# Memory attention on one core: the turn of a unit's maxima placed behind the own scores

### Which function is being tuned?

```python
def _L0_xattn_ref(queries, keys, values, wq_w, wq_b, wk_w, wk_b, wv_w, wv_b, mk, mv, wo_w, wo_b):
    # B = 4, S = 256, H = 16 heads, DK = DV = 64, MEM = 128
    q = (queries @ wq_w + wq_b).reshape(B, S, H, DK).transpose(0, 2, 1, 3)
    k_proj = keys @ wk_w + wk_b
    v_proj = values @ wv_w + wv_b
    k_ext = jnp.concatenate([k_proj, jnp.broadcast_to(mk, (B, MEM, H * DK))], axis=1)
    v_ext = jnp.concatenate([v_proj, jnp.broadcast_to(mv, (B, MEM, H * DV))], axis=1)
    ...
    scores = jnp.einsum('bhsd,bhtd->bhst', q, k) / jnp.sqrt(jnp.float32(DK))
    attn = jax.nn.softmax(scores, axis=-1)
    out = jnp.einsum('bhst,bhtd->bhsd', attn, v)
    return out.transpose(0, 2, 1, 3).reshape(B, S, H * DV) @ wo_w + wo_b
```

### Which lines change?

In the loop over the units, TensorE does the turn of the next unit's maxima after this unit's own scores, and no more ahead of them. The instructions themselves and the other engines' orders stay as they were.

```diff
             for n in range(UN + 2):
                 if n + 2 < UN:
                     row_scores(n + 2)
+                if n < UN:
+                    scores(n)
                 if n + 1 < UN:
                     turn_maxima(n + 1)
                 if n < UN:
-                    scores(n)
                     for kind, i in extras.get(n, []):
                         extra[kind](i)
                 if n >= 2:
                     values(n - 2)
```

### Where does the old version spend its time?

One profiled execution on the slowest core, in us unless ns is written; L12 is line 12 of the kernel. 1 busy time (PEld: TensorE's weight loads), 2 busy tenths in 40 slices (PEclk: granted clock), 3 DMA queues, 4 the chain that ended last, 5 costly groups with the idle time before them and its releaser, 6 DMA issues. The chain is left out here.

```text
span 897.4 us, 20916 instructions
## 1 busy us (share of the span) xinstructions
PE 687.6 (77%) x8356; PEld 523.1 (58%) x8356; DVE 629.1 (70%) x1312; ACT 489.5 (55%) x825; POOL 373.6 (42%) x316
## 2 busy tenths in 40 slices
PE   7995899999996038927797989797985389996353
PEld 2332578777775025615576987577985278775232
DVE  3896587777774953267698693797683578887676
ACT  4553687777773012214696535695533378885042
POOL 5694485555655500007497001596000285650000
PEclk9897899999999656976898999897999689998585
DMA  6564000000000000000000000000000000000000
GB/s 223 187 208 143 21 3 3 3 3 3 3 3 7 0 1 6 12 1 0 2 1 2 2 2 2 1 3 1 2 2 1 24 1 1 0 0 1 0 0 24
DMA packets 15988, 20.23 MB, mean 23 GB/s; under 512 B 3912, under 2 KB 12304, under 8 KB 15904
## 3 DMA queue, kind: packets, MB, share of 16 engines
q1 hardware_dynamic: 15472, 19.03, 6.6%
q10 hardware_dynamic: 432, 0.01, 0.0%
HBM read 18.44 MB, written 0.59 MB: 21 GB/s over the span
## 5 line engine op out<-in xcount | busy, mean ns | idle before, releaser
L672 POOL TENSOR_TENSOR probs_lo<-probs,probs_hi 128x768 f16<-128x768 f32 x64 | 105.0, 1642 | 70.6 <-ACT probs L862 63.2
L919 DVE TENSOR_REDUCE max_cols<-banks 128x2 f16<-128x768 f32 x64 | 61.5, 961 | 20.4 <-PE banks L749 20.2
L2168 POOL TENSOR_TENSOR nq_head_part<-nq_part,head_rows 128x1024 f16<-128x1024 f16 x32 | 59.9, 1893 | 32.4 <-PE banks L2205 31.3
L861 ACT ACTIVATE probs_hi<-banks 128x768 f16<-128x768 f32 x64 | 51.9, 810 | 26.3 <-PE banks L771 25.9
L2205 PE MATMUL banks<-nk_part,nq_head_part 128*128 128x256 f16 x384 | 53.4, 277 | 10.5 <-POOL nq_head_part L2168 9.5
L2281 ACT ACTIVATE n_probs<-banks,n_negmax 128x256 f32<-128x256 f32 x128 | 53.9, 474 | 13.6 <-DVE n_negmax L2329 12.9
L2334 DVE TENSOR_TENSOR n_probs_cols_part<-banks,n_probs_cols_part 128x512 f16<-128x512 f32 x64 | 44.0, 688 | 10.8 <-ACT n_probs_cols_part L2289 10.8
L862 ACT ACTIVATE probs<-banks 128x768 f32<-128x768 f32 x64 | 51.5, 805 | 0.0
L1503 POOL TENSOR_TENSOR g_diag_products<-g_probs,identity_two 128x512 f32<-128x512 f32 x32 | 40.6, 1270 | 21.1 <-ACT g_probs L1817 13.1
L2329 DVE TENSOR_REDUCE n_negmax<-banks 128x2 f32<-128x512 f32 x64 | 43.7, 683 | 7.2 <-PE banks L2205 7.0
L790 PE MATMUL banks<-values_hi,probs_hi 128*128 128x65 f16 x384 | 41.8, 194 | 6.7 <-DVE out_normal L936 3.7
(11 more groups left out here) (488 smaller groups left out, 2345.2 us busy)
## 6 DMA issues: line engine op xcount, KB each, us to landing
c_wide<-ssm_c_rows SPq DMA_DIRECT2D x8, 512.0 KB, 4.0
abs_z<-ssm_c_rows SPq DMA_DIRECT2D x4, 512.0 KB, 3.9
soft_tail<-ssm_c_rows SPq DMA_DIRECT2D x4, 512.0 KB, 3.5
x_rows<-in_x_dram SPq DMA_DIRECT2D x1, 512.0 KB, 4.4
ctx_rows<-in_ctx_dram SPq DMA_DIRECT2D x1, 512.0 KB, 5.1
mk_rows<-in_L_xattn_mk_dram SPq DMA_DIRECT2D x1, 512.0 KB, 5.8
xattn_w<-in_L_xattn_wq_w_dram SPq DMA_DIRECT2D x1, 512.0 KB, 6.3
xattn_w<-in_L_xattn_wk_w_dram SPq DMA_DIRECT2D x1, 512.0 KB, 7.1
```

The source lines that it names most:

```text
L672: nc.gpsimd.tensor_tensor(flat(e_lo[n % 3][:]), flat(e[n % 2][:]), flat(e_hi[n % 3][:]), ALU.subtract)\
L861: nc.scalar.activation(e_hi[n % 3][:], banks_of(("unit", n))[:, :, 0:KEYS], ACT.Exp, scale=DK ** -0.5)
L919: nc.vector.tensor_reduce(max_col[n % 2][:].rearrange("p (h n) -> p h n", h=2)[:, :, 0], row_banks[:, :, 0:KEYS], AX.X, ALU.max, negate=Tr ...
L2168: nc.gpsimd.tensor_tensor(qm[i][part][:], q_parts[part][:], sel[:, ds(head, 1)].broadcast_to([P, TOK]), ALU.mult).then_inc(qm_ready, 1)
```

### What were the times without the change?

| | us |
|---|---|
| time, median of 3 (lowest, highest) | 901.93 (899.02, 903.98) |
| profiled execution: its own time | 899.15 |
| its span in the profile | 897.4 |
| TensorE busy in the span | 687.6 |
| VectorE busy | 629.1 |
| ScalarE busy | 489.5 |
| GpSimd busy | 373.6 |

### What was predicted before the run?

The prediction took a TensorE-VectorE loop, not TensorE's work, to pace plain units. Terms of +13, +1.5, -4 and -1.5 us made +9 us: 910 us, between 903 and 915, with 0.72 on slower by over 0.5%.

### Faster or slower?

New time over old: 1.0188, so slower.

The changed kernel takes 918.04 us (median of 6, 916.39 to 919.92) against 901.38 for the kernel before: ratio 1.0188, 95% interval 1.0164 to 1.0212. It is slower, as forecast, but by 16.7 us and not by 9, and above the range of 903 to 915.

The account below looks back on a forecast made before the run.

Parts of the forecast that it names:

- plain units: Memory attention, units without projection or extra: about 19 rise from 1.91 to 2.6 us between row scores, +13 us.
- units with a projection: Memory attention: some 22 units with a projection alone go from 2.51 to 2.6 us, +1.5 us.
- the turn sits in a loop between TensorE and VectorE: Memory attention: the later turn delays VectorE's reduction, taking the loop from 1.91 to about 2.6 us in every unit.
- The estimate of what TensorE saves: Memory attention: one passage fewer between TensorE products over half the rows and over all, about 0.2 us a unit.
- units with value rows, turned outputs or an output keep the saving: Memory attention: about 19 units, longer than the loop anyway, keep about 0.2 us saved on TensorE, -4 us.
- the first units pay less: Start of the memory attention: the first units wait for weights and so pay less, -1.5 us.
- What the prediction held against its sum: Memory attention: some of the +9 us may be won back where longer plain units let ScalarE and GpSimd catch up.
- The strongest way to the other side: Memory attention: reduction not held up, TensorE alone pacing; all 63 units keep 0.2 us, about 889 us in total.

### Why was the prediction right in direction and too small in size?

The forecast was +9 us, to 910 us, between 903 and 915; measured were +16.7 us, 918.04 against 901.38. Its sum was +13 for plain units, +1.5 for units with a projection, -4 for units with value rows, a turn of outputs or an output, and -1.5 for the first units.

**The main cause, as predicted: the turn sits in a loop between TensorE and VectorE.** VectorE may not start the reduction of the next rough scores before the turn of the unit before has been written; the row scores behind that wait for the reduction and for the copy that follows it. The prediction read from the old profile that this loop, and not TensorE's work, paced the plain units at 1.91 us, and that putting the turn behind the own scores would make it about 2.6 us in every unit. Measured: 2.58 us in plain units. With VectorE's reduction made to wait for the own scores and TensorE's order untouched, the kernel took 923.73 us against 901.26, so the wait makes the loss. With the late turn in plain units alone, the attention grew by 11.95 us of the 15.8 that it grew in the changed kernel.

The old loop was only just the longer of the two, though. Before the change the row scores of a plain unit start 0.17 us behind the start of the last value product (213.67 to 213.84), and 0.12 us behind units with value rows, where TensorE has no wait. So TensorE's own work in a plain unit was about 1.86 us against the loop's 1.91, an estimate from these starts. A delay in the loop therefore came through in full in plain units; in units with a projection alone TensorE's own work, 2.51 us, hid all but 0.07 of it.

The turned maxima and the rough scores share PSUM banks. The Trainium skill, "PSUM — Partial Sum Buffer", section "PSUM bank collisions raise a hardware error", says to guard PSUM by bank and partition group and not by address. By that rule the reduction's wait for the turn could not just be dropped; that was not tried, and no run here shows a collision.

**The estimate of what TensorE saves, as predicted.** The prediction put about 0.2 us a unit on not having to pass between products over half the rows and over all rows. Turns of outputs went from 2.78 to 2.58 us and outputs from 4.39 to 4.18. In the changed kernel the next product over all rows starts 0.06 us behind the turn:

```profile
187.35 0.23 PE L749 MATMUL banks<-identity_h,max_cols 128*128 128x128 f16 x1
187.41 0.38 PE L718 MATMUL banks<-bv_parts,xm_64th 128*128 128x512 f16 x1
```

Before, the own scores over half the rows started 0.16 us behind it (245.63 to 245.79 us). The passage the other way costs as much: the first value product, over all rows, starts 0.15 us behind the last product over half of them (246.42 to 246.57 us), where pairs of those follow each other by 0.05. The new order has one passage less each way, about 0.1 us apiece: 0.2 us. The Trainium skill, "TensorEngine Tiling (Array Packing)", section "Key Properties", says that a change of the tiling mode drains TensorE; by that rule the passage costs time at each change, and the trace agrees with the 0.06 against 0.16 us and the 0.05 against 0.15 us.

**The step that failed: "units with value rows, turned outputs or an output keep the saving", put at -4 us, and "the first units pay less", put at -1.5.** Turns of outputs and outputs gave the expected 2.4 us. The units around the value rows did not: the second set of value rows in a sequence went from 3.59 to 4.25 us, so the sum over all such units was -1.1 us in place of -4; three plain units next to them cost 2.4 us more than the loop's 0.67 each; and the first four units, two of them with value rows, cost 2.8 us instead of paying less. The prediction followed the late copy to the next row scores only, and not to what VectorE does next in its own order. Behind the copy VectorE makes the low part of the value rows, and that sets a pair of PSUM banks free for the own scores after the next. The timeline of the changed kernel behind value rows:

```profile
191.93 0.28 DVE L927 CAST max_rows<-banks 128x128 f16<-128x128 f32 x1
192.13 1.22 DVE L948 TENSOR_TENSOR values_lo<-banks,values_hi 128x1024 f16<-128x1024 f32 x1
...
192.36 0.29 PE L737 MATMUL banks<-xqk_hi 64*128 64x256 f16 x2 [0.21 <-DVE max_rows L927]
...
193.40 0.28 PE L765 MATMUL banks<-xqk_hi 64*128 64x128 f16 x4 [0.70 <-DVE values_lo L948]
```

The values' low part comes directly behind the copy and takes 1.22 us. The row scores start 0.43 us behind the copy's start, but the own scores have to wait until 193.40, where elsewhere they follow the row scores by 0.17 us (189.78 to 189.95): about 0.87 us lost. This came in six units, 5 us in all. With the turn put back ahead of the own scores behind value rows only, the kernel took 910.62 us in place of 918.04, and the attention was 7.6 us shorter: 3.6 in these six units, 0.4 in the units behind value rows, 3.6 in the first four.

**The first units.** They hold the first two sets of value rows. From the first row scores to those of the seventh unit the kernel before took 22.7 us, the changed kernel 25.5, and the changed kernel with the turn put back behind value rows 21.9. Part of this is TensorE's clock. Windows of TensorE in the changed kernel (start and end us; length, busy us and instructions; granted clock, 1.00 being 2.4 GHz; the last two numbers are of the DMA), the second of them the second set of value rows:

```profile
97.50:99.80 2.30, 0.00 (x0) 1.00 0.01 4
99.80:102.90 3.10, 3.04 (x8) 0.59 0.00 0
```

in the kernel before:

```profile
97.80:99.60 1.80, 0.20 (x8) 1.00 0.00 0
99.60:101.50 1.90, 1.83 (x8) 1.00 0.00 0
```

and with VectorE's wait alone, TensorE's order as before:

```profile
97.70:100.10 2.40, 0.00 (x0) 1.00 0.00 0
100.10:102.00 1.90, 1.82 (x8) 1.00 0.00 0
```

TensorE had stood still for 2.45 us in the changed kernel and for 1.68 before, in both cases until the low part of the first value rows was there; then the same eight products ran mostly at the lower level, 1.2 GHz, and took 3.04 us in place of 1.83: 1.2 us. With the wait alone TensorE stood still for 2.48 us at the same place, and the eight products ran at 2.4 GHz and took 1.82 us. So the longer standstill does not by itself bring the lower clock. The interval between row scores that holds these products was 4.79 us before, 5.59 with the wait alone and 6.72 in the changed kernel: about 0.8 us of the loss there comes from the later values and about 1.1 from the clock, an estimate from three executions.

The clock in the first units also differs between executions whose order there is the same: with the late turn only in later units, those with value rows, turned outputs or an output, the first four took 16.51 us at a mean granted clock of 0.88, against 17.53 us at 0.81 in the kernel before. So about 1 us of the 2.8 lost in the first four units, and of the 3.6 won back there, is open.

**The smaller terms.** Plain units were put at +13 us; from the fifth unit on they gave +13.8: 11.4 by the loop's 0.67 in 17 units and 2.4 more in the three next to value rows. With the late turn in plain units alone these three already rose by 0.86 each, so at most 1.8 of the 2.4 is the wait for the values' low part. Units with a projection alone were put at +1.5, where 22 units from 2.51 to 2.6 would make 2.0; they gave +0.3, as one of them, 3.25 us long before, came down to 2.58, and five stayed at about 3.2. What the prediction held against its sum, that ScalarE and GpSimd might catch up, shows in that one unit only: before, TensorE waited 0.58 us in it for the low part of weights from GpSimd, and after the change no more. The strongest way to the other side, with the reduction not held up and a time of about 889 us, did not come: the reduction followed the turn by 0.33 us, and VectorE waited for it 48.9 us in all.

**Outside the attention.** The prediction put nothing on the rest of the kernel. The two spans differ by 2.9 us more than the attention does. The first projections of the next part took 7.7 us (302.9 to 310.6) against 6.3 (286.6 to 292.9), at a granted clock of 0.60 over the first 7 us against 0.80. The instructions there are the same; that accounts for 1.4 us in this pair of executions. The part behind the attention took from 631.1 to 636.7 us in the traces of the six kernels, which run the same instructions there, so the rest is within what executions differ by.

### To carry to other kernels

Before an instruction is moved on a busy engine, write down the loop that runs from it through the other engines and back, with starts and not busy shares: here TensorE was busy in 29.88 of 30 us, and yet a loop through VectorE was just as long as a plain unit, so that a delay in it came through in full. Then follow the delayed engine's own program order past the loop: all that it has queued behind the late instruction comes late too, and a buffer that it frees there may be a wait of its own. A move that saves 0.2 us can be kept where the unit is longer than the loop, and has to be left out where the loop is the longer of the two: the late turn in the units with value rows, turned outputs or an output alone measured 899.68 us against 901.26.

### What was not expected of the hardware?

In the changed kernel TensorE stood still for 2.45 us in the first units, and the granted clock over the eight products behind the gap was 0.59; before, behind 1.68 us of standstill at the same place, it was 1.00. A single pair like this invites the reading that the longer gap cost the clock. With VectorE's wait alone the gap was 2.48 us and the products behind it ran at 1.00, so that reading does not hold by itself; what decided the fall was not isolated.
